# A fused mixer and mixture-of-experts block: one order for every mixer step, six fills ahead of the rows, all shared pairs first, TensorE adding every other batch

### What is the reference?

```python
mod = (silu(c) @ wmod).reshape(8, 6, 1, 256)          # shift, scale and gate, twice
sa, ca, ga, sb, cb, gb = (mod[:, n] for n in range(6))
# ga and gb: the sign kept, the size at least 0.25
h = layernorm(x) * (1 + ca) + sa
p = h @ W_in.T
state_t = d * state_(t-1) + (1 - d) * p_t             # d = sigmoid(decay), a scan along the rows
x = x + ga * (states @ W_out.T + bias)
h = layernorm(x) * (1 + cb) + sb
scores = sqrt(softplus(h @ router_w.T))               # 32 experts
idx = top_k(scores + expert_bias, 4); topv = scores at idx, divided by their sum
out = sum over the 4 experts: topv * swiglu(h)        # clip(+-7), silu(g) * u, inner width 128
x = x + gb * (out + shared_swiglu(h))
```

### What was edited?

1. Every mixer step has one order. On ACT: `hT` of the next batch, `h2T`, `gatedT`, the router's functions, `normalise`, the copy of the rows. On PE `project` stands ahead of the transposes of the rows. Batch 0 is chosen inside step 2 as the others are in theirs. The statistics of x for its third and fourth quarters are both taken in step 1. The gate rows are computed in step 5 instead of 3.
2. `FIRST_FILLS` is 6 instead of 5: 24 fill DMAs stand before the wait for the sends, not 20.
3. All 8 shared jobs stand before the routed ones, and all 8 `base(b)` among the routed pairs.
4. POOL adds nothing. For batches 1, 3, 5 and 7 PE adds the four places: 4 matmuls with the identity into one PSUM bank, fp32, 512 columns each. DVE multiplies that bank by the gate and adds `xs`. DVE does all 8 batches in order.

```diff
-    FIRST_FILLS = 5
-    EARLY = B - LATE
+    FIRST_FILLS = 6
+    EARLY = B
-    POOL_SUMS = (1, 3, 5)
+    PE_SUMS = (1, 3, 5, 7)
...
         def chosen_at(s):
-            g = scored_at(s - 1)
-            return None if g == 0 else g
+            return scored_at(s - 1)
...
@@ block.scalar: hT moves from behind gatedT to the head of the step, normalise behind the router's functions
+                if batch(s + 1):
+                    act.wait_ge(xhT_ps, s + 2)
...
+                        ins = act.activation(hT[:, c, :], bank[0][:, c * S:(c + 1) * S], ACT.Identity,
...
-                if batch(s + 2) and s >= 1:
-                    normalise(s + 2)
...
+                if s == 1:
+                    for n in range(2, XL):
+                        first_rs(n)
+                if batch(s + 2) and s >= 1:
+                    normalise(s + 2)
...
@@ block.vector
-                if s == 3:
+                    for n in range(2, XL):
+                        first_norm_stats(n)
+                if s == 5:
                     gate_rows()
...
-                if scored_at(s) == 0:
-                    choose(0)
...
             def total_of(b):
                 q = slice(TPB * b, TPB * (b + 1))
+                gate = gate_b[:, b:b + 1, :].to_broadcast([P, TPB, D])
+                if b in PE_SUMS:
+                    n = PE_SUMS.index(b)
+                    dve.wait_ge(ysum_ps, n + 1)
+                    then(dve.tensor_tensor(sums[:, q, :], bank[n][:, :].rearrange("p (t d) -> p t d", t=TPB), gate,
+                                           ALU.mult))
+                else:
...
                 dve.tensor_tensor(sums[:, q, :], sums[:, q, :], rows_of(b), ALU.add).then_inc(sum_ok, 1)
...
@@ block.tensor
+                if batch(s + 1) and s >= 0:
+                    project(s + 1)
                 if batch(s - 1):
                     b = s - 1
                     at_least(pe, row_ok, b)
...
-                if batch(s + 1) and s >= 0:
-                    project(s + 1)
...
+            for n, b in enumerate(PE_SUMS):
+                q = slice(TPB * b, TPB * (b + 1))
+                pe.wait_ge(y_ld[b], 16)
...
+                for k in range(K):
+                    ins = pe.matmul(bank[n][:, :].rearrange("p (t d) -> p t d", t=TPB), ident[:, :],
+                                    y_all[:, q, k * D:(k + 1) * D], start=(k == 0), stop=(k == K - 1))
+                ins.then_inc(ysum_ps, 1)
```

More of the change, by code:

```diff
@@ L212, in adaln_block @@
         y_ld = [sem(f"y_ld{n}") for n in range(B)]
-        pool_step, base_ok, sum_ok, pool_ok = (sem(n) for n in ("pool_step", "base_ok", "sum_ok", "pool_ok"))
+        base_ok, ysum_ps, sum_ok = (sem(n) for n in ("base_ok", "ysum_ps", "sum_ok"))
         out_stored = sem("out_stored")
@@ L279, in _ @@
                   .then_inc(ld_experts, 16)
-                if b == 3:
+                if b == 5:
                     sp.wait_ge(gate_ok, 1)
@@ L283, in _ @@
                       .then_inc(gate_stored, 16)
-                if b == 5:
+                if b == 6:
                     sp.wait_ge(gate_stored, 16)
@@ L330, in _ @@
             for b in range(B):
[L331 to L334, removed]
+                sp.wait_ge(sum_ok, b + 1)
                 sp.dma_start(out_t[:, TPB * b:TPB * (b + 1), :], sums[:, TPB * b:TPB * (b + 1), :])\
@@ L381, in _ @@
                         .then_inc(y_sent[t % YR], 16)
[L384 to L399, removed]
         @block.scalar
@@ L436, in _ @@
                     normalise(1)
+                if batch(s + 1):
+                    act.wait_ge(xhT_ps, s + 2)
+                    if s + 1 == 0:
+                        act.wait_ge(modT_ok, 1)
+                    at_least(act, proj_ps, s + 1)
+                    for c in range(C):
+                        ins = act.activation(hT[:, c, :], bank[0][:, c * S:(c + 1) * S], ACT.Identity,
+                                             scale=modT[:, CA_T, c, s + 1:s + 2], bias=modT[:, SA_T, c, s + 1:s + 2])
+                    ins.then_inc(hT_ok, 1)
                 if batch(s - 1):
@@ L446, in _ @@
                     ins.then_inc(h2T_ok, 1)
-                if batch(s + 2) and s >= 1:
-                    normalise(s + 2)
+                if s == 0:
+                    first_rs(1)
                 if batch(s):
@@ L457, in _ @@
                     ins.then_inc(gatedT_ok, 1)
-                if batch(s + 1):
-                    act.wait_ge(xhT_ps, s + 2)
-                    if s + 1 == 0:
-                        act.wait_ge(modT_ok, 1)
-                    at_least(act, proj_ps, s + 1)
-                    for c in range(C):
-                        ins = act.activation(hT[:, c, :], bank[0][:, c * S:(c + 1) * S], ACT.Identity,
-                                             scale=modT[:, CA_T, c, s + 1:s + 2], bias=modT[:, SA_T, c, s + 1:s + 2])
-                    ins.then_inc(hT_ok, 1)
+                if s == 0:
+                    normalise(2)
                 if batch(s - 1):
@@ L479, in _ @@
                     act.activation(r3[:, :, :], r2[:, :, :], ACT.Ln).then_inc(r_ln, 1)
-                if s == 0:
-                    first_rs(1)
-                    normalise(2)
-                if 2 <= s + 1 < XL:
-                    first_rs(s + 1)
+                if s == 1:
[3 more added lines that the diff above has]
+                    normalise(s + 2)
                 if batch(s - 1):
@@ L741, in _ @@
                     ins.then_inc(var2_ok, 1)
-                if 2 <= s + 1 < XL:
-                    first_norm_shift(s + 1)
+                if s == 1:
+                    for n in range(2, XL):
+                        first_norm_shift(n)
                 if batch(s - 1):
@@ L899, in rank @@
                     pe.wait_ge(consts2, 7)
-                if g == 1:
+                if g == 3:
                     pe.wait_ge(gate_ok, 1)
```

38 lines of the change are left out of this document (15 added, 23 removed).

### What does the profiler show before the change?

How to read it: one execution, slowest core, us unless ns; L and a number is a source line. 1 busy time by engine, 2 the same in 40 slices (tenths; PEclk the granted TensorE clock), 3 DMA queues, 4 the chain that set the end, 5 groups by cost and what they waited for, 6 DMA issues and landing times.

```text
span 356.0 us, 5648 instructions
## 1 busy us (share of the span) xinstructions
PE 260.2 (73%) x1388; PEld 224.5 (63%) x1388; DVE 214.9 (60%) x653; ACT 166.5 (47%) x436; POOL 188.0 (53%) x199
## 2 busy tenths in 40 slices
PE   1979496777546753899999999999999999800000
PEld 1867385666434543688888888888888888700000
DVE  3365749888767530368856555655565555319996
ACT  3257367887650121346465655565556555500000
POOL 5000352777777750017676665556556666718970
PEclk9998769999856895999999999999999999965555
DMA  7705445799997956775555455555455410069921
GB/s 249 247 0 224 161 164 195 261 315 327 414 317 232 314 215 188 217 204 166 158 168 165 157 178 163 163 166 182 148 175 160 146 53 3 1 219 413 398 89 60
DMA packets 31471, 69.18 MB, mean 194 GB/s; under 512 B 6426, under 2 KB 22972, under 8 KB 29776
## 3 DMA queue, kind: packets, MB, share of 16 engines
q1 hardware_dynamic: 23200, 48.29, 41.4%
q0 software_dynamic: 7808, 18.95, 14.5%
q10 hardware_dynamic: 432, 1.58, 1.1%
HBM read 47.64 MB, written 30.58 MB: 220 GB/s over the span
## 4 chain that ended last, share of the span: by engine, by line
PE 54%; DVE 17%; issue 8%; POOL 7%; DMA 5%; ACT 5%; SPq 3%; ACTq 0%; POOLq 0%; DVEq 0%
PE bank L1031 22%; PE bank L1056 11%; POOL sent_dram L370 6%; PE bank L1007 6%; PE bank L942 4%; PE bank L1042 3%; DVE w L847 3%; PE bank L960 2%; PE bank L881 2%; SPq L296 2%; DVE w L851 2%; ACT mix_room L508 2%; DMA wmod_s<-in_wmod_a_dram 2%; DVE w L849 2%; DVE w L848 2%
## 5 line engine op out<-in xcount | busy, mean ns | idle before, releaser
L379 POOL DMA_INDIRECT expert_out_dram<-mix_room,goes x96 | 97.7, 1018 | 84.2 <-ACT mix_room L541 60.7
L370 POOL DMA_INDIRECT sent_dram<-packed,slot_of x64 | 62.4, 976 | 62.5 <-DVE slot_of L703 36.0
L1031 PE MATMUL bank<-w,wmod_s 128*128 x384 | 91.3, 381 | 1.2 <-issue 0.9
L1031 PEld LDWEIGHTS bank<-w,wmod_s 128*128 128x128 f32 x384 | 69.2, 190 | 9.6 <-issue 2.1
L527 ACT ACTIVATE mix_room<-bank 128x256 f32<-128x256 f32 x56 | 21.5, 384 | 80.3 <-PE bank L1042 80.3
L800 DVE TENSOR_TENSOR mix_room<-mix_room,wa_T 128x256 f32<-128x256 f32 x56 | 24.8, 442 | 55.9 <-ACT mix_room L523 55.9
L1056 PE MATMUL bank<-w,mix_room 128*128 (+1 forms) x224 | 57.7, 380 | 0.9 <-ACT mix_room L527 0.9
L795 DVE TENSOR_SCALAR wa_T<-bank 128x512 f32<-128x512 f32 x56 | 38.6, 689 | 29.1 <-PE bank L1031 29.1
L1056 PEld LDWEIGHTS bank<-w,mix_room 128*128 128x128 f32 x224 | 42.5, 190 | 7.2 <-ACT mix_room L527 1.4
L541 ACT ACTIVATE mix_room<-bank,sel 128x256 f32<-128x256 f32 x96 | 40.2, 477 | 0.0
L1007 PE MATMUL bank<-ident,packed 128*128 128x128 f32 x192 | 29.5, 276 | 9.5 <-DMA packed<-sent_dram 9.5
(11 more groups left out here) (164 smaller groups left out, 362.3 us busy)
## 6 DMA issues: line engine op xcount, KB each, us to landing
packed<-sent_dram SPq DMA_DIRECT2D x96, 160.0 KB, 2.3
w<-in_experts_t_dram SPq DMA_DIRECT2D x8, 1536.0 KB
w<-expert_out_dram SPq DMA_DIRECT2D x8, 1024.0 KB, 12.0
sent_dram<-zero_rows_dram SPq DMA_DIRECT2D x32, 160.0 KB, 2.8
xs<-in_x_dram SPq DMA_DIRECT2D x4, 512.0 KB, 11.0
out_dram<-w SPq DMA_DIRECT2D x8, 256.0 KB, 2.1
expert_out_dram<-mix_room,goes POOLq DMA_INDIRECT x96, 2.4
sent_dram<-packed,slot_of POOLq DMA_INDIRECT x64
```

What stands on the lines that cost most here:

```text
L370: pool.indirect_dma_start(sent_dram, bass.IndirectOffsetOnAxis(ap=slot_of[:, t, k:k + 1], axis=0), packed[:, t, :], None).then_inc(sent, 16)
L379: pool.indirect_dma_start(y_dram, bass.IndirectOffsetOnAxis(ap=goes[:, t % YR:t % YR + 1], axis=0), yo[:, t % YR, :], None, bounds_check=T ...
L1031: ins = pe.matmul(bank[2 + j % 2][:, g * D:(g + 1) * D], x_T[:, c, :], w[:, c, :], start=(c == 0), stop=(c == C - 1))
```

### How fast was the old version?

| | |
|---|---|
| median of 3 runs | 356.03 us (355.25 to 356.86) |
| profiled execution, its own time | 357.8 us |
| its span, first to last instruction | 356.0 us |
| busy in the span | PE 260.2, DVE 214.9, POOL 188.0, ACT 166.5 us |
| mean granted TensorE clock | 0.878 |

### What was predicted before the run?

Bounds: POOL's sends up to 136 us, PE in the routed pairs, DVE and POOL together at the end. Gains 6.9 + 0.6 + 10.0 = 17.5 us off 356.0 gave 338.5; forecast 334.5 to 342, 8-in-10 range 333.5 to 346.

### Did it help?

The kernel now needs 4.7% less time.

The changed kernel takes **338.63 us** (median of 4 runs, 338.35 to 342.41) beside 356.44 us of the kernel before on the same chip (4 runs, 355.25 to 356.96). The ratio is 0.953, with a 95% interval of 0.946 to 0.960. The forecast was 338.5 us. The profiled execution took 338.85, its span is 337.0, and 19.0 us are gone from the span of 356.0.

A forecast was written before the change was run, and what follows sets the result against it.

The forecast's parts named there:

- the last one's landing time in an old trace: Last of POOL's 64 sends, ahead of the first rows: starts at 123.0, lands at 125.6; 2.55 us in the trace before.

The follow-up runs named there:

- e6: Changed kernel with only batch 0's choice put back to the end of step 1: 347.21 us, ratio 0.973 to the kernel before.
- e5: Changed kernel with only PE's mixer order put back, transposes of the rows ahead of the next projection: 339.38 us, ratio 0.952 to the kernel before.
- e12: The changed kernel run again without an edit, on one chip beside other variants: 341.48 us, ratio 0.956 to the kernel before.

### What carries over to other kernels?

Move the one step that closes a hole in a queue which is then full for the rest of the phase (here one choice, worth 7 to 8 us: e6 beside e5, on the same chip), and ask what the reordering around it brings by itself (here nothing that could be measured). Before transfers are pulled ahead of a wait, ask what the awaited transfer shares with them: the last one's landing time in an old trace held here only where the fills were out of the DMA engines by then. And try the engine that is short by itself before you give it a helper: DVE alone was 5 to 6 us faster than DVE with GpSimd, while TensorE's help left every addition of DVE at its own duration.

### What did the runs show of the hardware?

- The sends are issued by GpSimd and the fills by SP, and yet the fills' packets lengthen a send's landing from 2.48 to between 4.7 and 5.15 us, and to 5.94 in e6. The Trainium skill (DMA: Bandwidth & Descriptors, Issuing engines are not separate DMA queues) says that DMAs of all issuing engines run on the same 16 engines and interleave; the shares of q0 and q1 above agree.
- GpSimd's and DVE's additions on SBUF go in step, 8.3 us a batch for each, where DVE alone takes 3.32. The Trainium skill (SBUF — State Buffer, Who interferes with whom) says that a DVE instruction with two SBUF inputs contends with a GpSimd instruction that reads SBUF, and that the ports they share are an exclusive lock; a DVE instruction of 0.69 that takes 1.63 beside a GpSimd one of 1.59 fits that.
- TensorE's addition of four fp32 blocks of 512 columns through the identity takes 3.70 us a batch at the upper clock, and 5.38 for the first batch, which came behind 14.83 us without a matmul and began at the lower one (granted clock 0.50 up to 316.5 us).
- One kernel's time moves by 4 us from execution to execution (338.35 to 342.41, and 339.44 to 343.26 in e12). In the profiles the first send comes at 40.3 to 43.2 with batch 0's choice in step 2, latest where the lower clock falls in the steps ahead of it. That this is what moves the time is likely but not shown, and what makes the clock fall in one step and not in the next stays open; so a difference below 2 us between two of these variants is told only by several runs of both on the same chip.
